# The order of a mixture-of-experts layer's weight loads in SyncE's queue

### Which function is being tuned?

```python
scores_aE = x_aD @ router_DE                       # 2048 tokens, 8 experts
vals_aK, idx_aK = jax.lax.top_k(scores_aE, 1)
gates_Ea = jax.nn.sigmoid(masked_aE).T
routed_in_EaD = gates_Ea[:, :, None] * x_aD[None, :, :]
mid_EaF = silu(einsum('ead,edf->eaf', routed_in_EaD, w1_eDF)) * einsum('ead,edf->eaf', routed_in_EaD, w3_eDF)   # F = 704
routed_out_EaD = einsum('eaf,efd->ead', mid_EaF, w2_eFD)
shared_aD = silu(x_aD @ ws1_DF) * (x_aD @ ws3_DF) @ ws2_FD
out_aD = shared_aD + routed_out_EaD.sum(axis=0)
```

### What does the change do?

The load of slot 3 goes ahead of the load of tile 2's first-layer weights and of the last store. In each of the turns for tiles 3 to 7 the tile's first-layer weights are issued ahead of slot t+1's second-layer weights.

```diff
--- before.py
+++ after.py
@@ -1351,13 +1351,13 @@
 
             for g in range(NG - 1):
                 store_base(g)
+            load_output(RAW)
             load_hidden(2, 0)
             store_base(NG - 1)
-            load_output(RAW)
             for t in range(3, NE):
+                load_hidden(t, t % 2)
                 if t + RAW - 2 < NE:
                     load_output(t + RAW - 2)
-                load_hidden(t, t % 2)
             with sp.Fori(NE // 2, (NT - 1) // 2) as i:
                 load_hidden(2 * i, 0)
                 load_hidden(2 * i + 1, 1)
```

### What does the profiler show before the change?

How to read it: one execution, slowest core, us unless ns; L and a number is a source line. 1 busy time by engine, 2 the same in 40 slices (tenths; PEclk the granted TensorE clock), 3 DMA queues, 4 the chain that set the end, 5 groups by cost and what they waited for, 6 DMA issues and landing times. The chain is left out here.

```text
span 706.0 us, 18044 instructions
## 1 busy us (share of the span) xinstructions
PE 689.7 (98%) x6037; PEld 640.1 (91%) x6038; DVE 474.6 (67%) x993; ACT 439.8 (62%) x1208; POOL 255.9 (36%) x406
## 2 busy tenths in 40 slices
PE   7899999999999999999999999999999899999997
PEld 7789999899899998999989978898889899999997
DVE  5878888887877878888888675366545655333343
ACT  4787887887878878788787875242344544223232
POOL 4924223232332321422546541057131344423333
PEclk9999999999999999999999999999999999999999
DMA  8343444444444343444445433004557976767660
GB/s 296 95 124 96 123 112 115 117 107 115 112 125 109 98 134 106 108 124 104 117 118 137 116 81 127 1 0 117 163 204 267 326 284 231 274 234 273 224 256 12
DMA packets 54473, 103.80 MB, mean 147 GB/s; under 512 B 12700, under 2 KB 32926, under 8 KB 51744
## 3 DMA queue, kind: packets, MB, share of 16 engines
q1 hardware_dynamic: 44336, 85.80, 39.4%
q0 software_dynamic: 7072, 14.71, 7.5%
q10 hardware_dynamic: 3024, 2.76, 1.3%
HBM read 59.81 MB, written 12.74 MB: 103 GB/s over the span
## 5 line engine op out<-in xcount | busy, mean ns | idle before, releaser
L915 PE MATMUL PS<-BIG 128*128 128x256 f32 (+1 forms) x1164 | 196.0, 322 | 0.6 <-issue 0.4
L915 PEld LDWEIGHTS PS<-BIG 128*128 128x128 f32 x1164 | 166.1, 189 | 14.8 <-issue 1.0
L1908 PE MATMUL PS<-XST,W 128*128 128x128 f32 x1012 | 118.4, 277 | 1.9 <-issue 1.9
L582 ACT ACTIVATE PR<-PS,NMX 128x256 f32<-128x256 f32 x256 | 117.8, 475 | 2.9 <-DVE NMX L740 2.8
L1908 PEld LDWEIGHTS PS<-XST,W 128*128 128x128 f32 x1012 | 116.5, 194 | 2.2 <-issue 2.1
L591 ACT ACTIVATE PR<-PR,RINV 128x256 f32<-128x256 f32 x256 | 105.9, 517 | 0.4 <-DVE RINV L747 0.4
L752 DVE STREAM_TRANSPOSE PR<-PR 128x512 f32<-128x512 f32 x124 | 80.6, 687 | 2.5 <-ACT PR L591 2.0
L437 POOL DMA_DIRECT2D PT<-PR x128 | 64.6, 510 | 44.0 <-DVE PR L752 37.3
L740 DVE TENSOR_REDUCE NMX<-PS 128x4 f32<-128x1024 f32 x64 | 75.4, 1197 | 1.8 <-PE PS L973 1.8
L935 PE MATMUL PS<-KVF,WQ 128*128 128x128 f32 x512 | 65.6, 281 | 1.6 <-DVE BIG L728 1.1
L935 PEld LDWEIGHTS PS<-KVF,WQ 128*128 128x128 f32 x512 | 59.6, 192 | 7.0 <-issue 5.0
(11 more groups left out here) (190 smaller groups left out, 1192.7 us busy)
## 6 DMA issues: line engine op xcount, KB each, us to landing
W<-in_w SPq DMA_DIRECT2D x21, 1408.0 KB, 5.9
PT<-PR SPq DMA_DIRECT2D x368, 64.0 KB, 2.0
PT<-PR POOLq DMA_DIRECT2D x128, 64.0 KB, 2.4
W<-in_w SPq DMA_DIRECT2D x8, 640.0 KB, 4.0
xs_sorted<-ZERO SPq DMA_DIRECT2D x26, 128.5 KB, 3.1
W<-in_w SPq DMA_DIRECT2D x8, 352.0 KB, 3.4
XS<-xs_sorted ACTq DMA_DIRECT2D x21, 128.5 KB, 2.8
RC<-in_ctx SPq DMA_DIRECT2D x16, 128.0 KB, 2.7
```

The costliest lines, as they stand in the source:

```text
L582: last = act.activation(probs, logits, ACT.Exp, bias=NMX[:, g, own, p % 2:p % 2 + 1], accum_out=SUM[:, p, own:own + 1])
L915: last = pe.matmul(dst, stat(s, k), mov(m, k), start=n == 0, stop=n == len(todo) - 1)
L1908: last = pe.matmul(h[:, P * c:P * (c + 1)], lhs13(W13[par], k, c), XST[par][:, k, :], start=k == 0, stop=k == KD - 1)
```

### What were the times without the change?

| | us |
|---|---|
| median of 3 runs | 709.05 |
| the profiled execution | 707.77 |
| its span | 706.0 |
| TensorE matmul busy in the span | 689.7 (98%) |
| VectorE busy | 474.6 (67%) |
| ScalarE busy | 439.8 (62%) |
| GpSimd busy | 255.9 (36%) |

### What was expected?

The prediction took TensorE's back-to-back matmuls to set the time from the routed tiles on; 709.05 less a 1.89 us gap and 1.70 us of slowed product gave 705.5 us, range 704.8 to 707.2.

### What happened to the run time?

Change in run time: -0.24%.

| | before, us | after, us |
|---|---|---|
| median (19 runs each, side by side) | 709.06 (707.98 to 712.35) | 707.52 (706.86 to 709.80) |
| ratio after/before, 95% interval | | 0.9976 (0.9965 to 0.9986) |
| the profiled execution | 707.77 | 707.51 |
| its span | 706.0 | 705.8 |
| TensorE matmul busy | 689.7 | 688.9 |

The change is worth 1.54 us by the medians, 1.70 us by the ratio (709.06 x 0.0024), with 1.0 to 2.5 us in its interval. The forecast was about 3.6 us. The two spans differ by only 0.2 us, so the traces have to be read stage by stage.

The account below looks back on a forecast made before the run.

Parts of the forecast that it names:

- the sum, 709.05 - 1.89 - 1.70: Whole kernel: the time before, less TensorE's idle gap and the slower product at the fifth routed tile, gives 705.5 us.
- The gap of 1.89 us: TensorE's idle time ahead of the fifth routed tile's hidden product, from a late first-layer weight load; all 1.89 us go.
- The clock term of 1.70 us: Fifth routed tile's hidden product: 6.78 us instead of 5.08 with a granted clock of 0.74; the 1.70 us go.
- The forecast's fallback: Fifth routed tile: the clock drop stays without its gap, and the kernel takes 707.2 us.
- fills idle DMA time: Fourth slot's load leaves near 532.5, not at 540.51, filling a stretch where the DMA engines were 0.26 busy.
- later tiles' weights also come in time: Tiles after the fifth: each needs 7.8 us of loading per 7.1 us tile; the lead covers the shortfall for three tiles.
- The strongest rival: Routed tiles: DMA engines near their limit let two later tiles wait as the fifth did, 712.6 us; chance of slower 0.04.

### Why was the prediction right about the gap and wrong in its size?

**What the change gained.** The prediction said that TensorE waits for the fifth tile's first-layer weights because they are requested late and behind other weights, and that the new order ends this. That holds. Before, SyncE issued one expert's second-layer weights (704 KB) ahead of the next tile's first-layer weights (1,408 KB), and TensorE ran dry waiting for the latter: 1.89 and 1.14 us ahead of the fifth tile's product in two traces, 0 in both traces of the changed kernel. With only the order in the turns for tiles 3 to 7 changed the kernel took 707.44 us (ratio 0.9969, 0.9955 to 0.9983), as fast as the whole change (707.52 us, 0.9976, 0.9965 to 0.9986) within the intervals; and with the old order but the second-layer loads of four experts cut from 704 to 192 KB it took 707.58 us, against 709.23. The main cause of the gain is that first-layer weights no longer wait behind second-layer ones. How much of it is the bytes ahead and how much the request 1.8 us later stays open: with the bytes cut and the late request kept, one trace has no gap at the fifth tile and another still has 0.93 us at the sixth.

**The step that failed is the sum, 709.05 - 1.89 - 1.70.** Its terms are a gap of TensorE and the slowing of the product behind it at a lower clock. Both were taken out of one trace and off the median of other executions. That trace's execution took 707.77 us, 1.3 us less than the median, and was fast for one reason and slow for another:

| | first trace before | second trace before | after |
|---|---|---|---|
| the execution, us | 707.77 | 708.69 | 707.51 |
| TensorE's waits in the shared expert | 0.2 | 2.6 | 2.6 |
| start of first routed product | 525.45 | 528.05 | 528.20 |
| idle ahead of the fifth tile's product | 1.89 | 1.14 | 0 |
| that product | 6.78 | 5.15 | 5.08 |
| first to ninth product start | 67.16 | 65.40 | 64.05 |

With the second trace the sum closes: 65.40 - 64.05 = 1.35 us, or 65.40 - 63.93 = 1.47 us with a second trace of the changed kernel, against 1.54 us by the medians. So the loads' order cost an execution like the second trace's about 2 us (65.40 - 63.41, the distance with only the turns changed and no wait left), not 3.6.

**The gap of 1.89 us** was of the right kind and place, and larger than in the other trace of the kernel before: 1.14 us there, with another 0.22 us ahead of the sixth tile. From the issue of the fifth tile's weights to its product it was 9.25 us in the first trace (553.17 to 562.42) and 8.46 in the second (555.79 to 564.25). Why the first was slower was not tried.

**The clock term of 1.70 us** was the larger error: in the second trace that product is 0.07 us longer than after the change (5.15 against 5.08). In the first trace the granted clock was 0.74 over the stretch behind the gap, and the product took 6.78 us; it stood at 0.50, the lower of its two levels (1.2 GHz), from 564 to 566 us and at 1.00 again from 567 us. In the second trace it stood at 1.00, with the product at 5.15 us, and likewise behind gaps of 1.22, 0.57 and 0.93 us in three variants. A fall to the lower level is thus not what such a gap usually brings here. The clocks of single executions agree. Of 43 more executions of the kernel before, 12 have a mean granted clock of 0.998 or less, as the first trace had, and their median is 710.35 us; the other 31 have 709.10 us. So the 709.05 us that the sum began with matches the executions without such a fall, which hold no 1.70 us to take off. Where the clock fell in those 12 is not on record: in a trace of another variant, with 0.997, it was at 24 to 32 us, far from the routed tiles. The Trainium skill, page "TensorE: Matmul & The Clock Gate", section "What's actually happening", says that the clock depends on how busy the array has recently been, and is throttled by default; the first trace agrees in kind (0.74 after 1.89 us of idling), the others show that a gap of about 1 us need not bring a fall.

**The forecast's fallback** was 707.2 us, should the gap go and the low clock stay. It is near the result by coincidence: in both traces of the changed kernel the clock was 1.00 there. The stated range ended at 707.2, 0.3 us under the measured 707.52.

**That the fourth expert's second-layer load, issued earlier, fills idle DMA time** was right as a fact (the DMA share in 535 to 539.5 us rose from 0.26 to 0.83) and brought no gain that the times show: with this load alone moved, the kernel took 709.41 us, ratio 1.0006 (0.9989 to 1.0024), with the gap at 1.22 us.

**That later tiles' weights also come in time** was nearly right. The two traces of the changed kernel have 0.28 and 0.33 us of waiting at the eighth tile, and are 0.5 to 0.6 us longer from first to ninth product than the one with only the turns changed. Whether the move of the fourth expert's load causes this is open: the times do not separate the two kernels.

**The strongest rival**, two later tiles waiting at 712.6 us, did not come about, and neither trace of the changed kernel has TensorE waiting for a gather.

### What carries over to other kernels?

A trace is one execution. If its own time is off the median by as much as the effect in question (here 1.3 us against 1.54 us), read the effect's terms from a second trace before taking them off the median, and do not book a fallen clock as a fixed cost when one trace alone shows it. Where two kinds of load share a queue while the DMA engines are nearly full (share 0.94 in the stretch here), issue first the one whose consumer is next. With the single load ahead of the fifth tile's weights cut to 192 KB, the next two tiles waited 0.57 and 0.23 us and the time stood at 709.25 us; with the order changed for tiles 3 to 7 no wait was left and it was 707.44 us.

### What did the runs show of the hardware?

VectorE and ScalarE can be released some 3.5 us after TensorE's trace shows the matmuls done: in the second trace of the kernel before, the 68 matmuls are over at 491.76 us and the last add starts at 495.27; in the first they are over at 492.20 and it starts at 492.24. In seven of eight traces, which are of six different SyncE programs, TensorE waited about 0.7 to 0.8 us and 1.6 to 1.7 us in the shared expert, always at the same two places; in one trace it did not. The adds that follow each second-layer group came 1.6 us after the one before in that trace, and 4.2 and 2.5 us after in the second trace of the same kernel. The profile names the releaser as remote for some of them. What delays the release was not tried and stays open. As one trace of the kernel before and both of the changed kernel have the same 2.6 us, it does not explain the difference between their medians, and it is more than the 2 us that the loads' order cost.
